# Where the first half of each probabilities-times-values product stands in TensorE's order, in a network of two attentions and two expert layers

### Which function is being tuned?

```python
x = x + attn_a(layernorm(x))   # 8 heads of 16, causal, with a geometric term per head, output projection
x = x + ffn(layernorm(x))      # 8 experts, 2 chosen for each token, 128 -> 512 -> 128, layernorm behind
x = x + attn_b(layernorm(x))   # 16 heads of 8, not causal, no output projection
x = x + ffn(layernorm(x))      # the same experts again
# in both attentions:
attn = softmax(scores)                           # over the 256 keys
out  = einsum('bhqk,bhkd->bqhd', attn, v)        # the product that the change moves
```

### What was edited?

The call of the first half, `weigh(.., 0)`, is moved down in TensorE's order to just ahead of the second half, `weigh(.., 1)`, in both attentions: twice per step in the first, four times in the second. The second halves stay where they are among the other pieces, and no instruction is added or left out. What stood between the two halves (banks, transposes, logits, values, subtractions) now runs ahead of both.

```diff
--- before.py
+++ after.py
@@ -860,21 +860,21 @@
                     tokens_back(None)
                     maxima_rows()
                     banks(0, 1)
-                    weigh(LAST, 0, 0)
                     ln_columns()
                     banks(0, 2)
+                    weigh(LAST, 0, 0)
                     weigh(LAST, 0, 1)
                     max_bank(1, 0)
                     input_columns()
                     more(1, 1)
                     exp_bank(EXPS, 0, 0)
                     queries_keys()
-                    weigh(LAST, 1, 0)
                     logits()
                     more(1, 1)
                     banks(1, 1)
                     values()
                     less(1)
+                    weigh(LAST, 1, 0)
                     weigh(LAST, 1, 1)
                     pe.wait_ge("v_sb", count(4))
                     if OUT in on_:
@@ -898,39 +898,39 @@
                     banks(0, 0)
                     maxima_rows()
                     banks(0, 1)
-                    weigh(LAST, 2, 0)
                     banks(0, 2)
                     ln_columns()
                     banks(0, 3)
+                    weigh(LAST, 2, 0)
                     weigh(LAST, 2, 1)
                     max_bank(1, 0)
                     queries_keys()
                     exp_bank(EXPS, 0, 0)
                     banks(1, 1)
                     values()
-                    weigh(LAST, 3, 0)
                     banks(1, 2)
                     less(1)
                     banks(1, 3)
                     input_columns()
                     more(1)
+                    weigh(LAST, 3, 0)
                     weigh(LAST, 3, 1)
                     banks(2, 0)
-                    weigh(EXPS, 0, 0)
                     logits()
                     more(1)
                     banks(2, 1)
                     less(2)
                     tokens_back(0)
                     banks(2, 2)
+                    weigh(EXPS, 0, 0)
                     weigh(EXPS, 0, 1)
                     banks(2, 3)
                     banks(3, 0)
                     tokens_back(1)
                     banks(3, 1)
-                    weigh(EXPS, 1, 0)
                     banks(3, 2)
                     banks(3, 3)
+                    weigh(EXPS, 1, 0)
                     weigh(EXPS, 1, 1)
                     ranks()
                 if isinstance(s, int) and s == TABLE_AT:
```

### What did one profiled run look like?

How to read it: one execution, slowest core, us unless ns; L and a number is a source line. 1 busy time by engine, 2 the same in 40 slices (tenths; PEclk the granted TensorE clock), 3 DMA queues, 4 the chain that set the end, 5 groups by cost and what they waited for, 6 DMA issues and landing times.

```text
span 935.2 us, 20787 instructions
## 1 busy us (share of the span) xinstructions
PE 789.1 (84%) x6270; PEld 564.8 (60%) x6270; DVE 617.6 (66%) x2219; ACT 475.2 (51%) x1130; POOL 451.1 (48%) x581
## 2 busy tenths in 40 slices
PE   3799999987997999915999999999998899999920
PEld 1456666654886999902455555555553587999920
DVE  3556666674574666644878888888885465666657
ACT  3466666653332334302577777777775333333324
POOL 3013545444474485531424656665332465666643
PEclk9899999997899999955799999999997699999965
DMA  8545545532676777615444344444320477777764
GB/s 222 121 108 126 133 123 135 134 91 72 189 218 205 229 234 230 185 45 152 115 125 132 102 137 139 113 131 128 100 79 25 134 224 245 236 232 231 219 165 123
DMA packets 111662, 142.23 MB, mean 152 GB/s; under 512 B 14912, under 2 KB 90560, under 8 KB 108992
## 3 DMA queue, kind: packets, MB, share of 16 engines
q1 hardware_dynamic: 102480, 122.19, 46.9%
q0 software_dynamic: 9088, 18.89, 6.1%
HBM read 102.89 MB, written 36.66 MB: 149 GB/s over the span
## 4 chain that ended last, share of the span: by engine, by line
PE 59%; DVE 14%; DMA 7%; issue 6%; ACT 6%; SPq 3%; POOL 3%; POOLq 0%; ACTq 0%; DVEq 0%
PE attn L1445 14%; PE attn L735 7%; PE score L1436 7%; PE max L1436 6%; PE max L701 6%; DVE mx L984 5%; PE score L677 5%; PE misc L771 3%; PE misc L743 3%; PE misc L801 2%; ACT prob L454 2%; PE attn L1425 2%; DMA qst<-scr 2%; ACT parts L471 1%; PE misc L792 1%
## 5 line engine op out<-in xcount | busy, mean ns | idle before, releaser
L984 DVE TENSOR_REDUCE mx<-max 128x2 f32<-128x512 f32 x352 | 236.8, 683 | 74.3 <-PE max L701 71.0
L454 ACT ACTIVATE prob<-score 128x512 f32<-128x512 f32 x352 | 206.4, 602 | 112.6 <-PE score L677 109.0
L1521 POOL DMA_INDIRECT ys<-yt,idw x156 | 150.4, 964 | 119.1 <-DVE yt L1496 91.1
L1268 POOL DMA_INDIRECT xs<-row,index x128 | 128.8, 1006 | 150.0 <-ACT prob L454 134.1
L1445 PE MATMUL attn<-wsl,prob 128*128 128x128 f32 x1248 | 155.8, 278 | 2.1 <-DVE prob L1509 1.6
L701 PE MATMUL max<-kst,qst 72*128 72x256 bf16 (+2 forms) x768 | 140.9, 273 | 18.7 <-DVE mx L984 12.0
L1445 PEld LDWEIGHTS attn<-wsl,prob 128*128 128x128 f32 x1248 | 147.9, 194 | 3.9 <-DVE prob L1509 2.9
L677 PE MATMUL score<-qst,kst 74*128 74x256 bf16 (+2 forms) x768 | 139.3, 272 | 2.9 <-DVE mparts L1114 1.5
L1461 ACT ACTIVATE prob<-score,wsl 128x256 f32<-128x256 f32 x78 | 37.0, 474 | 187.8 <-PE score L1436 187.6
L735 PE MATMUL attn<-prob,vaug 128*32 128x256 f32 (+1 forms) x1536 | 121.0, 389 | 0.8 <-ACT prob L454 0.4
L701 PEld LDWEIGHTS max<-kst,qst 72*128 72x128 bf16 (+1 forms) x768 | 62.1, 101 | 79.9 <-DVE mx L984 35.9
(11 more groups left out here) (145 smaller groups left out, 1188.9 us busy)
## 6 DMA issues: line engine op xcount, KB each, us to landing
wsl<-in_wall SPq DMA_DIRECT2D x78, 578.0 KB, 4.2
scr<-parts SPq DMA_DIRECT2D x32, 384.0 KB, 3.0
qst<-scr SPq DMA_DIRECT2D x64, 192.0 KB
xt<-xs SPq DMA_DIRECT2D x78, 132.0 KB
kst<-scr SPq DMA_DIRECT2D x16, 576.0 KB
row<-row SPq DMA_DIRECT2D x32, 128.0 KB, 4.8
yg<-ys SPq DMA_DIRECT2D x32, 128.0 KB, 2.9
kst<-scr SPq DMA_DIRECT2D x16, 192.0 KB
```

The source lines that it names most:

```text
L454: nc.scalar.activation(prob[:, g % 2, k, :], pS[(g * NB + k) % 2][:, :], ACT.Exp)\
L984: nc.vector.tensor_reduce(mx[:, sl[4], a:a + 2 * n - 1:2], pM[(g * NB + k) % 2][:, :].rearrange("p (h w) -> p h w", h=n), axis=AX.X, op=AL ...
L1268: nc.gpsimd.indirect_dma_start(out=xs, out_offset=bass.IndirectOffsetOnAxis(ap=index[:, slot, c, k:k + 1], axis=0), in_=row[:, slot, c, k, ...
L1521: nc.gpsimd.indirect_dma_start(out=ys, out_offset=bass.IndirectOffsetOnAxis(ap=idw[:, k, c, 0:1].bitcast(U32), axis=0), in_=yt[:, k, c, :] ...
```

### How fast was the old version?

| what | value |
|---|---|
| time, median of 3 (lowest, highest) | 935.12 us (932.55, 941.67) |
| profiled execution: its time, its span | 936.99 us, 935.2 us |
| TensorE matmul busy, mean granted clock | 789.1 us (84%), 0.923 |
| VectorE, ScalarE, GpSimd busy | 617.6 us (66%), 475.2 us (51%), 451.1 us (48%) |
| TensorE's share of the chain that ended last | 59% |
| `attn` matmuls of line 735 (the product moved) | x1536, 121.0 us, mean 389 ns; idle before them 0.8 us |
| `max` matmuls of line 701 | x768, 140.9 us; idle before them 18.7 us, 12.0 us of it for VectorE's maxima |
| `score` matmuls of line 677 | x768, 139.3 us; idle before them 2.9 us |

### What was predicted before the run?

TensorE was taken as the busiest engine in both attentions (11.43 of 12.31 us, 16.49 of 17.60 us a step). Of 8 to 21 us possible over 96 pairs, 16 x 0.7 = 11 us was expected: 924 us, range 914 to 934.

### What happened to the run time?

Run time went up by 0.99%.

| | before | after |
|---|---|---|
| time, median of 14 runs each (lowest, highest) | 935.56 us (931.42, 943.92) | 947.05 us (939.15, 953.88) |
| ratio after to before, 95% interval | | 1.0099 (1.0066 to 1.0132) |
| profiled execution: its time, its span | 936.99 us, 935.2 us | 942.97 us, 941.2 us |
| mean granted clock of the profiled execution | 0.923 | 0.927 |

The kernel became 1% slower. The profiled execution of after is a quick one (942.97 us, near the low end), so it shows only about 6 us of the loss.

A forecast was written before the change was run, and what follows sets the result against it.

The forecast's parts named there:

- A pair saves 0.08 to 0.22 us: On TensorE in both attentions, two adjacent halves save one entry and most of one drain; 96 pairs, 8 to 21 us.
- Not all of it arrives: 0.5 of 0.88 us per step in the second attention, 0.2 of 0.44 in the first: Part of each step's saving is lost to VectorE's longer gap and the logits' lost filler; 16 x 0.7 = 11 us remain.
- The clock was taken to stay at 1.00: Inside both attentions, TensorE's step times were taken at a granted clock of 1.00.
- Slower if VectorE's longer gap costs 0.45 us in each of 16 steps, 942 us: Slower case, second attention: halves save almost nothing and VectorE's gap, already 0.90 us, costs 0.45 us a step; chance 0.07.

### Why was the prediction wrong?

The main cause of the measured loss is one of the six moves: in the second attention the first half of group 2 left its place between the second and the third pair of banks at the head of a step. With that one line put back in the changed kernel, and the other five pairs still merged, the kernel took 933.74 us, ratio 0.9959 (0.9931 to 0.9987) to before, where the whole change had 947.05 us and 1.0099 (1.0066 to 1.0132). With that one move alone in the old kernel it took 953.13 us, ratio 1.0183 (1.0139 to 1.0227).

- **"A pair saves 0.08 to 0.22 us": right, at the upper end.** Two halves held TensorE for 0.57 us each and 0.08 us more to enter; a pair holds it for 1.01 us and is entered once, so 0.21 us is saved. The trace after shows the matmuls of line 735 busy for 100.5 us instead of 121.0. That the four products of 32 output rows run beside one another, on which the sum rested, holds as well: eight instructions of 0.39 us each lie within 0.64 us. The Trainium skill says on the page "TensorE: Matmul & The Clock Gate", section "Part 3: Packing small matmuls — row/col tiling", that such small products run at the same time in one array; this trace agrees.

- **"Not all of it arrives: 0.5 of 0.88 us per step in the second attention, 0.2 of 0.44 in the first": this step failed.** Nothing arrived: the steady steps became longer, 17.60 to 17.85 us and 12.31 to 12.43 us. The forecast weighed one place where VectorE is kept waiting (0.90 us idle before, 1.88 us after) and took it for the one that counts. It was not: with three of the four pairs of the second attention merged, the one ahead of that place among them, the kernel took 930.28 us, ratio 0.9941 (0.9917 to 0.9965). The place that counts is the head of the step. There VectorE has three small pieces to do between two maxima, 1.0 us in the trace, and a half product of 0.57 us was what TensorE did meanwhile. Without it TensorE waits 0.18 and 0.48 us where it waited 0.33 us once, and reaches the fourth bank no earlier (2.82 us behind the first, 2.83 before). So the half that was free there now costs what it adds to the pair, 1.01 less 0.57 us, and a steady step of after is 0.43 us longer than the same step with that one line put back (17.85 and 17.42 us). The other three merges of the second attention brought 0.18 us a step (17.60 to 17.42 us), which is also less than the forecast. Twelve steps of the second attention took 208.30 us before, 210.87 us after and 205.52 us with that line put back.

- **The clock was taken to stay at 1.00.** Right behind those waits the granted clock fell to 0.50 (from 2.4 to 1.2 GHz) in some steps, and such a step took about 1.6 to 3 us more. One execution of each kernel was profiled. The twelve steps held two such falls with the second attention's moves alone (214.02 us), two with the whole change and the first attention's transposes moved (214.45 us), and five with the one move alone (223.62 us). They held none in the six kernels that leave this half in its old place and the second halves in theirs; with all pairs merged at the place of the first halves, where other waits are longer, there was one. The profiled execution of the whole change held none, though its steps have the same waits, so what makes the difference from step to step is not shown. A section of the Trainium skill's page "TensorE: Matmul & The Clock Gate", "A second HAM failure mode: psum-queue depth-cycling", describes TensorE swinging between its two clocks because it idles briefly between groups of matmuls as it cycles through PSUM banks. The traces agree in part: waits for PSUM banks of 0.37 and 0.60 us stand ahead of a fall, and waits as long stand in steps without one.

- **"Slower if VectorE's longer gap costs 0.45 us in each of 16 steps, 942 us": right in kind, wrong in place and size.** Lost cover was the cause. But the gap named was not the one that cost, and only one place of six was worked out; this side got a chance of 0.07.

- **The first attention.** Its two moves alone cost 0.9% (940.53 us against 934.99 us, 1.0089, 1.0058 to 1.0120). Of that the nine steady steps show 1.2 us: the transposes of the normalised tokens wait 0.49 us for the second part of the row maxima, which VectorE writes, and the logits 0.18 us for their transposed input. Moving those transposes behind the next banks in the changed kernel took the nine steps from 112.3 to 109.4 us, but the whole stayed at 943.32 us, ratio 1.0091 (1.0063 to 1.0119). Where the rest lies stays open: its last steps run partly at the low clock in every execution profiled and vary by over 4 us with the same order. It is also open why the two attentions' losses, 0.9% and 0.8% alone, make 1.0% together; with the second attention's one line put back, the first attention's moves make a difference of only 0.2% (0.9959 with them, 0.9941 without), within the intervals.

- **Not located:** putting that one line back is worth 1.4%, 13 us by the two medians. The twelve steps account for 5.4 us in an execution without a fall and for about 8.5 us in one with two falls (214.02 less 205.52 us). The traces do not place the rest. The mean granted clock of the executions that the ratios count gives an estimate: it was 0.923 with the whole change and 0.931 with that line put back, so about 145 and 129 us of their spans ran at 0.50. At half the clock 16 us more would cost up to 8 us, which with the 5.4 us would be the 13 us. Where in those executions the clock was low was not recorded, so this stays an estimate.

### What carries over to other kernels?

On an engine that runs its pieces in a fixed order, a piece that waits for nobody can be free where it stands, because it fills a wait that would be there without it. Look up, for each place that it leaves, what the next piece there waits for, and whether the engine waited there already. Then try the moves one by one: the longest new wait in the trace (0.63 us for the router's input) was not the one that cost, and the other five merges together were a gain of 0.4% once the sixth was undone. When a change takes work out of the busiest engine and the time grows, count the waits per step and read the granted clock right behind them, in more than one execution.

### What did the runs show of the hardware?

- In the kernel with the one move alone, short waits for VectorE, 0.37 and 0.60 us within 3 us, with TensorE busy for 4.61 of the 6 us around them, were followed by a granted clock of 0.50 for about 7 us; the step took 21.3 us instead of 18.0 us. Waits of 0.48 and 0.61 us at the head of another step of the same execution (520 to 522 us) were followed by no fall.
- A half of four products side by side, at a granted clock of 1.00, holds TensorE for 0.57 us, and two halves directly behind one another for 1.01 us.
- The four steps behind the nine steady ones of the first attention ran partly at the low clock in every execution profiled, and with the same order, that of before, they took 44.1 to 48.5 us.
